# Two-layer attention and feed-forward kernel: another order of PE, DVE and ACT work in the rounds of the first latent attention

## The diff under test

Layer 0 alone (`l == 0`) changes. PE's order in a round becomes scores, `narrow`, `weighted`, `weight_sum`, `wide`, `output`, `queries`, `transposes`. On DVE the two heads of a pair are normalized after one reciprocal over both sums (the last pair keeps the old form), and the weight passes go from rounds (3, 4, 5) and (6, 7) to (4, 5, 7) and (8, 9): ahead of the rope up to round 7, behind the normalization in rounds 8 and 9. The scale of each weight is taken one DVE round later. On ACT the context copy and the sums of magnitudes go ahead of the copies of queries and probabilities.

```diff
--- before.py
+++ after.py
@@ -59,7 +59,7 @@
 WARM_EXPERTS_NORM = (2, 2)
 WARM_FFN_NORM = 4
 SUMS_AT = (2, 4, 6)
-QUANT_AT = ((3, 4, 5), (6, 7))
+QUANT_AT = ((4, 5, 7), (8, 9))
 SPLIT_AT = (PAIRS + 1, PAIRS + 3)
 SCALED_ON_ACT = 2
 WHOLE = ((0, 0), (1, 2))
@@ -689,12 +689,16 @@
                         fuse(1, FUSE_DRAIN[:1])
                     if 0 <= t - 2 < PAIRS:
                         scores(t - 2)
+                    if 0 <= t - 1 < PAIRS:
+                        narrow(t - 1)
+                    if l == 0 and 0 <= t - 4 < PAIRS:
+                        weighted(t - 4)
                     if l == 0 and t - 1 in SUMS_AT:
                         weight_sum(SUMS_AT.index(t - 1))
                     if l == 0 and t < PAIRS:
                         wide(t)
-                    if 0 <= t - 1 < PAIRS:
-                        narrow(t - 1)
+                    if l == 0 and 0 <= t - 5 < PAIRS:
+                        output(t - 5)
                     if l == 1 and t == 1:
                         fuse(1, FUSE_LAST)
                     if l == 1 and t in range(2, 4):
@@ -703,10 +707,10 @@
                         queries(t // 2 + 1)
                     if 0 <= t - 3 - l < PAIRS:
                         transposes(t - 3 - l)
-                    if 0 <= t - 4 - l < PAIRS:
-                        weighted(t - 4 - l)
-                    if 0 <= t - 5 - l < PAIRS:
-                        output(t - 5 - l)
+                    if l == 1 and 0 <= t - 5 < PAIRS:
+                        weighted(t - 5)
+                    if l == 1 and 0 <= t - 6 < PAIRS:
+                        output(t - 6)
                     if l == 0 and t == PAIRS + 1:
                         fuse(1, FUSE_DRAIN[1:])
 
@@ -997,6 +1001,13 @@
 
                 def norm(t):
                     n = base + t
+                    if l == 0 and t < PAIRS - 1:
+                        dve.wait_ge(sem("exp_done"), 2 * n + 2)
+                        link(v.reciprocal(einv[:, n % 2, :], esum[:, n % 2, :]))
+                        for e in range(2):
+                            last = v.tensor_scalar(expw(l, t)[:, e, :], expw(l, t)[:, e, :], einv[:, n % 2, e:e + 1], None, ALU.mult)
+                        last.then_inc(sem("normed"), 1)
+                        return
                     for e in range(2):
                         dve.wait_ge(sem("exp_done"), 2 * n + e + 1)
                         link(v.reciprocal(einv[:, n % 2, e:e + 1], esum[:, n % 2, e:e + 1]))
@@ -1010,21 +1021,26 @@
                         dve.wait_ge(sem("y_done"), n - 1)
                     v.tensor_copy(CCT[:, n % 2, :], PB[5][:, 0:P]).then_inc(sem("cc_copied"), 1)
 
+                def passes(t):
+                    for n, steps in enumerate(QUANT_AT):
+                        for step, at in enumerate(steps):
+                            if t == at:
+                                weights_quantized(WQ_ORDER[n], step)
+
                 for t in range(PAIRS + 5):
                     if 0 <= t - 2 < PAIRS:
                         largest(t - 2)
-                    if l == 0 and t - 1 in SUMS_AT:
-                        weight_scale(SUMS_AT.index(t - 1))
+                    if l == 0 and t - 2 in SUMS_AT:
+                        weight_scale(SUMS_AT.index(t - 2))
                     if l == 0 and t < PAIRS:
+                        passes(t)
                         rope(t)
                     if 0 <= t - 2 - l < PAIRS:
                         norm(t - 2 - l)
+                    if l == 0 and t >= PAIRS:
+                        passes(t)
                     if l == 1 and 0 <= t - 5 < PAIRS:
                         contexts(t - 5)
-                    for n, steps in enumerate(QUANT_AT):
-                        for step, at in enumerate(steps):
-                            if l == 0 and t == at:
-                                weights_quantized(WQ_ORDER[n], step)
                 if l == 0:
                     weights_quantized(WQ_ORDER[1], 2)
                     for step in range(2):
@@ -1312,14 +1328,14 @@
                         exps(t - 2)
                     if l == 0 and 0 <= t - 1 < PAIRS - 1:
                         query_copied(t - 1)
+                    if l == 0 and 0 <= t - 4 < PAIRS:
+                        contexts(t - 4)
+                    if l == 0 and t < 6:
+                        magnitudes(t // 2, t % 2)
                     if l == 0 and t % 2 == 0 and t // 2 + 1 < NHG:
                         queries_copied(t // 2 + 1)
                     if 0 <= t - 3 - l < PAIRS and not (l == 1 and t > PAIRS):
                         probabilities(t - 3 - l)
-                    if l == 0 and 0 <= t - 4 < PAIRS:
-                        contexts(t - 4)
-                    if l == 0 and t < 6:
-                        magnitudes(t // 2, t % 2)
                     if l == 0 and t == PAIRS + 1:
                         fuse(1, FUSE_DRAIN[1:])
                     if l == 1 and t in SPLIT_AT:
```

## What the kernel has to compute

```python
# first latent attention: 16 heads, HK=128, CQ=192, C=64, R=64; q = layernorm(x), kv = ctx_512 with rope
q_hk  = (q @ Wq.T).reshape(B, S, H, K)
q_big = rope(einsum('bshk,hkq->bshq', q_hk, w_kc_q))
q_r   = einsum('bshq,hqr->bhsr', q_big, W_qr)
k_r   = einsum('bld,hdr->bhlr', kv_r, W_kr)
attn  = softmax(einsum('bhsr,bhlr->bhsl', q_r, k_r))
ctx_c = einsum('bhsl,bld->bhsd', attn, kv_r)
x     = x + (per head: ctx_c @ w_kc_kv.T) @ Wo.T
# then a feed-forward whose three weights are quantized whole:
scale = mean(abs(w)) + 1e-5;  wq = clip(round(w / scale), -1, 1)
```

## The kernel as it stood

| what | value |
|---|---|
| median of 3 runs | 217.24 us (216.7 to 217.48) |
| the profiled execution's own time, its span on the slowest core | 216.23 us, 214.7 us |
| PE, DVE, ACT busy, whole span | 89%, 59%, 55% |
| rounds with PE full, 79.6 to 109.3 us: PE, DVE, ACT busy | 29.11, 22.38, 19.95 of 29.70 us |
| end of the attention, 109.3 to 116.5 us: PE, DVE, ACT busy | 6.42, 5.30, 3.75 of 7.20 us |
| granted PE clock in both stretches | 1.00 |

### Profiler output for the unedited kernel

How to read it: one execution, slowest core, us unless ns; L and a number is a source line. 1 busy time by engine, 2 the same in 40 slices (tenths; PEclk the granted TensorE clock), 3 DMA queues, 4 the chain that set the end, 5 groups by cost and what they waited for, 6 DMA issues and landing times.

```text
span 214.7 us, 4453 instructions; the slowest of 8 cores (212.9 to 214.7 us)
## 1 busy us (share of the span) xinstructions
PE 191.2 (89%) x1284; PEld 139.0 (65%) x1285; DVE 127.5 (59%) x379; ACT 118.2 (55%) x265; POOL 55.1 (26%) x42
## 2 busy tenths in 40 slices
PE   0978996999999999999989788878898989999995
PEld 0534674888867877877656476645565557688883
DVE  2355594994620457878758785424767358957620
ACT  2136946843534557765573785567776527555230
POOL 1014895980010000000000101127000635937200
PEclk9999999999999999999999999999999987999999
DMA  4999999999999999999945073000500040073300
GB/s 78 294 330 334 334 330 349 340 322 317 347 329 336 328 341 340 328 270 225 256 166 192 8 247 145 3 0 0 198 2 2 5 154 41 0 293 102 98 0 24
DMA packets 8471, 41.91 MB, mean 195 GB/s; under 512 B 960, under 2 KB 1792, under 8 KB 6272
## 3 DMA queue, kind: packets, MB, share of 16 engines
q1 hardware_dynamic: 8448, 41.63, 60.3%
HBM read 41.50 MB, written 0.13 MB: 194 GB/s over the span
## 4 chain that ended last, share of the span: by engine, by line
PE 72%; DVE 8%; issue 7%; DMA 6%; ACT 5%; POOL 1%; DVEq 1%; ACTq 0%; POOLq 0%; SPq 0%
PE banks L552 12%; PE banks L572 11%; DMA ringGU<-in_w 5%; PE banks L530 4%; PE banks L652 4%; PE banks L635 4%; PE banks L621 4%; PE banks L609 4%; PE banks L682 4%; PE banks L674 3%; PE banks L664 3%; PE banks L459 3%; PE banks L563 3%; ACT WORK L1280 2%; PE banks L640 2%
## 5 line engine op out<-in xcount | busy, mean ns | idle before, releaser
L552 PE MATMUL banks<-WGr,XTr 128*128 128x512 f32 (+1 forms) x144 | 38.4, 417 | 0.5 <-POOL WGr L1371 0.4
L552 PEld LDWEIGHTS banks<-WGr,XTr 128*128 128x128 f32 x144 | 28.0, 196 | 7.0 <-issue 1.5
L1158 ACT CAST WGr<-ringGU 128x1024 fp32r<-128x1024 f32 x24 | 24.6, 1043 | 10.9 <-PE banks L552 6.4
L1371 POOL TENSOR_TENSOR WGr<-ringGU,WGr 128x1024 fp32r<-128x1024 f32 x12 | 29.5, 2454 | 2.2 <-ACT WGr L1158 2.2
L572 PE MATMUL banks<-ringD,WORK 128*128 128x256 f32 (+1 forms) x112 | 26.6, 381 | 0.0
L572 PEld LDWEIGHTS banks<-ringD,WORK 128*128 128x128 f32 (+1 forms) x112 | 20.2, 190 | 2.8 <-issue 0.7
L1380 POOL TENSOR_TENSOR WGr<-ringGU,WGr 128x512 fp32r<-128x512 f32 x12 | 17.8, 1486 | 14.4 <-ACT WGr L1158 9.4
L1280 ACT ACTIVATE WORK<-banks,WORK,rstd 128x256 f32<-128x256 f32 x32 | 17.8, 560 | 2.7 <-DVE WORK L995 1.8
L1389 POOL TENSOR_TENSOR rstd<-vare,minus_half 128x1 f32<-128x1 f32 x9 | 5.0, 550 | 54.0 <-ACT twork L1127 30.6
L917 DVE TENSOR_TENSOR WGr<-ringGU,WGr 128x512 fp32r<-128x512 f32 x10 | 14.4, 1441 | 5.5 <-ACT WGr L1158 5.5
L931 DVE SCALAR_TENSOR_TENSOR WORK<-banks,score,WORK 128x176 f32<-128x176 f32 (+12 forms) x46 | 14.4, 371 | 5.0 <-PE banks L552 3.4
(11 more groups left out here) (231 smaller groups left out, 343.5 us busy)
## 6 DMA issues: line engine op xcount, KB each, us to landing
ringGU<-in_w SPq DMA_DIRECT2D x14, 1024.0 KB, 9.1
ringD<-in_w SPq DMA_DIRECT2D x14, 512.0 KB, 11.6
rawB<-in_B SPq DMA_DIRECT2D x4, 960.0 KB, 18.3
rawB<-in_B SPq DMA_DIRECT2D x4, 896.0 KB, 11.7
rawA<-in_A SPq DMA_DIRECT2D x4, 896.0 KB, 15.5
ringGU<-in_w1ffn SPq DMA_DIRECT2D x3, 1024.0 KB, 20.1
rawA<-in_Wq SPq DMA_DIRECT2D x4, 512.0 KB, 13.8
rawA<-in_Kq SPq DMA_DIRECT2D x4, 384.0 KB, 17.2
```

Source lines behind the costliest of these rows:

```text
L552: last = mm(bank[:, 0:width(g)], XTr[:, x, k, :], WGr[:, m % 2, y, w, k * GW:k * GW + width(g)], start=(k == 0 and x + y == 0), stop=(k == ...
L1158: sc.copy(WGr[:, m % 2, 0, w, :], ringGU[:, ring_slot(f, g), w * KD * GW:(w + 1) * KD * GW]).then_inc(sem(("gate_high", "up_high")[w]), 1)
L1371: g_.tensor_tensor(WGr[:, m % 2, 1, 1, :], ringGU[:, ring_slot(f, g), o:2 * o], WGr[:, m % 2, 0, 1, :].bitcast(F32), ALU.subtract)\
```

## Forecast, written ahead of the run

PE bounds the rounds up to 109.2 us, then the last pair's maximum, exponentials, normalization, products and DVE's weight passes; 217.24 - 0.3 (earlier normalization) + 1.3 (fourth pass) = 218.2, said as 218.0 us, range 216.1 to 219.4 us.

## On the chip

Slower: a run takes 1.1% more time than it did.

The changed kernel takes 219.41 us where the kernel before takes 217.24 us; the ratio is 1.0109, 95% interval 1.0081 to 1.0138. It is slower, by 1.1%. The ratio leaves out executions of a slower kind: three of the changed kernel above 230 us and two of the kernel before, at 220.07 and 220.44 us.

What follows compares the result with a forecast made beforehand.

Steps and rivals of the forecast that it cites:

- Each change of the array's shape: On PE in the attention rounds: each change priced at 0.15 us, a full round going from six changes to three.
- PE's rounds were to lose 2.4 us of work: All attention rounds together: about 16 fewer changes of the array's shape, saving some 2.4 us of PE time.
- waits for the rope: `wide` late in its round hides less rope before `narrow`: 0.9 us round 2, 0.5 round 4, 0.5 over rounds 5-7.
- PE to lead by 0.5 us: PE over the attention rounds: a lead of about 0.5 us after 2.4 us saved and about 1.9 us of waits.
- The pass of round 8: DVE, before the last pair's maximum: can hold it until about 109.1 us (was 109.38); last normalization only about 0.3 us earlier.
- four passes to follow the last normalization: DVE at the attention's end: four passes where there were three, about 1.3 us each.
- The forecast of the addition: Residual addition closing the attention: from 116.57 us to about 117.5 us, behind DVE's passes.
- PE's own tail: Transposes, exposed copy, two weighted products, outputs at the attention's end: some 3.5 us, hidden under 5.2 us of passes.
- the sum that turned the addition's delay straight into the time: What follows hangs on the addition: 217.24 - 0.3 + 1.3 = 218.2 us, said as 218.0 us.

## Afterwards

### Why the prediction missed

The prediction was 218.0 us in a range to 219.4 us, most likely within 0.5%; measured were 219.41 us and 1.09% more. The measured time lies just beyond the upper end of the range. The central value had the direction right and a third of the size (0.8 of 2.2 us).

The main cause is DVE's passes over the feed-forward's weights at the attention's end. With the two passes of rounds 8 and 9 left out, the changed kernel takes 0.9974 of the kernel before, where it takes 1.0109 with them. They act in two ways. Directly, they put the residual addition at 47.94 us behind the stage's first product instead of 46.95 us on every core that keeps its clock. And the pass ahead of the last maximum delays the exponentials, behind which ACT's copy of the probabilities stands. PE, which has run out of other products, idles 1.84 us for that copy, where it idles 0.84 us without the two passes. Together with a second stretch of 0.98 us, which PE's new order brings with or without them, that stands against a single 0.78 us before. On three of eight cores the granted clock then fell from 1.00 to 0.50 (2.4 to 1.2 GHz), for 6.8 to 10.2 us, and it fell ahead of the second stretch. Cores with a lowered clock end about 3 us later than cores at full clock, and the slowest of eight is what counts: 21 of 64 cores had a mean clock below 0.985, against 3 of 160 in other executions of the kernel before. With unread products in both idle stretches no core fell in that stage. The Trainium skill ("TensorE: Matmul & The Clock Gate", "What's actually happening") says that the clock has a half and a full state set by how busy PE has been; the trace agrees, with 0.50 and 1.00.

Point by point:

- Each change of the array's shape was priced at 0.15 us: right. The transposes and the weighted products went from 0.59 to 0.44 us, the output product from 0.63 to 0.43 us. The Trainium skill ("TensorEngine Tiling (Array Packing)", "Key Properties") says that changing the tiling mode drains TensorE; the trace agrees, with 0.15 to 0.20 us for one change on these products.
- PE's rounds were to lose 2.4 us of work, waits for the rope to give back about 1.9 us, and PE to lead by 0.5 us: a little too dark. The waits for the rope were 0.9 us in round 2, as forecast, 0.5 us in round 4, as forecast, and about 0.1 us in each of rounds 6 to 8 instead of 0.5 us together. Up to the last `narrow` PE was busy for 1.8 us less and idle for 0.8 us more, a lead of 1.03 us. The forecast missed that the kernel before had waits of its own to lose there, 0.51 and 0.35 us for ACT in rounds 2 and 3.
- The pass of round 8 was to hold the last maximum, and four passes to follow the last normalization: right. DVE's new order alone, with PE's old one, moved the addition by 2.0 us, 0.7 and 1.3 us of it from these two; the new order of PE and ACT gave 1.0 us back. The forecast of the addition (0.9 us later) was off by 0.1 us.
- The step that failed is that PE's own tail (transposes, a copy that it waits for, two weighted products, outputs) takes some 3.5 us and is hidden under 5.2 us of passes, and with it the sum that turned the addition's delay straight into the time. The tail was mis-sized even at full clock: from the end of the last normalization to the end of the last output product it took 4.8 us (110.60 to 115.37 us), which left 0.4 us under the passes and not 1.7 us. And PE's idleness had no price in the sum, but it cost the clock: at half clock the tail took 6.1 to 7.0 us and came out from under the passes (addition at 48.8 to 49.7 us behind the first product), and the half clock outlasted the addition, to 120.3 us on one core and about 122.7 us on two. It was not asked what PE's idleness does, nor what the slowest of eight cores makes of an event that hits a third of them.
- For cores that kept their clock the time did follow the addition: cores with a mean clock of 0.999 or more span 214.0 us on average, 213.3 us in the kernel before and 212.8 us with the two passes left out, with the addition at 47.94, 46.95 and 46.45 us. By them alone the loss would have been about 0.7 us, an estimate from these spans, and close to the forecast.

What stays open is how the second half of the loss divides. With unread products in the two idle stretches cores with a low clock went from 21 of 64 to 6 of 56, but the kernel still took 1.008 (1.0029 to 1.0131) of the kernel before, where the addition alone would give about 1.005 (an estimate, 1.0 of 217 us). Its interval holds both that and the changed kernel's 1.0109. In its traces the clock fell in three other places: in the first feed-forward, near 40 us, in the stage behind the attention, and between 174 and 182 us, where the kernel before falls too. In the first feed-forward every version waits for ACT, 0.2 to 2.5 us; the cores that fell there had waited 1.9 us or more, but others that had waited as long did not fall. Four of eight cores fell in the stage behind the attention when DVE's new order ran alone, with the addition 2.0 us late and PE waiting 1.2 and 1.1 us in a row, and none did in the profile of the kernel before, where PE waits there once, 1.1 to 1.3 us. That a late addition makes falls there likelier fits this but was not isolated; why the first feed-forward fell more often in some executions was not explained.

### What to carry to other kernels

When a bottleneck engine is made faster, look at where the helper's work goes that used to fit its rounds: background work pushed behind the last dependent step sits in front of whatever closes the stage, and its price there can be read before any run (0.7 + 1.3 us here, against 1.0 us won). Where one chain is hidden under another, work out the margin: it was 0.4 us here, not 1.7 us. Then look at the idle time that the faster engine gets, even where a longer chain hides it: idle stretches such as the 1.84 and 0.98 us here can cost TensorE's clock on some of the cores, and the slowest core sets the time. The orders of several engines are one design: the new order of PE and ACT alone left the addition at 51.13 us and DVE's alone at 48.97 us, both later than the whole change (47.94 us).

### What the runs showed of the hardware

At the attention's end the clock fell on three of eight cores that ran the same instructions with the same idle stretches (1.82 to 1.84 us, then 0.98 us); the same trace thus holds cores at 1.00 and at 0.50. The longest idle stretch ahead of the fall was 1.84 us, and PE was busy 2.18 of the 4.00 us before it on core 2. With single stretches of 0.78 us (kernel before) and 1.47 us (DVE's new order alone) none of eight cores fell in that place. With six unread products in the two stretches of the changed kernel none of eight did either.

The timing of a stage is else remarkably fixed: from first product to addition all eight cores of the kernel before took 46.95 to 47.11 us, and the five cores of the changed kernel that were at full clock up to there 47.94 to 47.96 us, so a difference of 0.1 us within a stage can be read from one profile though the whole time scatters by 1%.
